# Householder loop in an eigensolver: the shrinking matrix kept from column 0, Q updated on TensorE, norm by GpSimd, columns by ScalarE

## The chip, the cores and the metric

The kernel runs on all eight cores of one Trainium2 chip, four cores on each of two dies. A batch of 128 graphs is split over the cores, 16 graphs each; every core computes the small eigenproblem for itself, so all eight do the same serial work at the start. The metric is the time in microseconds of the slowest core, the median over runs. Below, PE is TensorE, DVE is VectorE, ACT is ScalarE, POOL is GpSimd, SP is SyncE.

## The reference, cut to what matters

```
h = max(layernorm(x), 0);  x = x + L0(h, adj, ...)       # x: 128 x 120 x 512
h = max(layernorm(x), 0);  x = x + L1(h, adj, ...)

L0:  Ln = normalised Laplacian of adj                     # 120 x 120
     _, U = eigh(Ln)                                      # all eigenvectors
     agg = einsum('vn,bvd->bnd', U, features) ...         # two dense layers, a pooled attention
     return einsum('nv,bvd->bnd', U, z) + z
L1:  two row-normalised causal 120 x 120 kernels of h, mixed by a gate, applied to h @ W_V, times W_O
```

`eigh` of a 120 x 120 matrix is needed before any graph can pass through `L0`. The kernel reduces `Ln` to a tridiagonal matrix with 118 Householder steps (gathering the product of the reflections in a matrix Q), finds the eigenvalues by counting signs of pivots, solves for the eigenvectors of the tridiagonal matrix, and multiplies them by Q.

## The kernel before, in words

The program has one instruction stream per engine, written out by hand, with a named semaphore for each value that passes between engines (`hh["y"]`, `hh["u"]` and so on). There is no planner; the order on each engine is the order of the code. It has these stages:

- Start: the Laplacian is built from `adj` and made symmetric (lines L434 to L461).
- The Householder loop: `for j in range(STEPS)`, 118 steps, on PE (from L250), DVE (from L471), ACT (from L369) and POOL (from L202).
- The search for eigenvalues and the solution for eigenvectors (DVE from L543), while PE, ACT and POOL work off the front part of the 16 graphs and the products of weights.
- The graphs, in four groups of four.

In step j the current row `x` (row j of the shrinking matrix, repeated on 120 partitions, in `rowx[j % 2]`) lies in columns j + 1 to 119. The step goes like this, with the profile's name for each value:

- DVE sums the squares of `x` (L479, `hh_c_s`) and takes the same vector as a column by a product with the identity (L481, `hh_c_xsum`). ACT takes the square root (L366, `hh_c_norm`). DVE forms the sign, a mask for a row that is already zero, the reciprocal of the norm, and from them `nbeta`, the negated reflected length (L483 to L498).
- POOL forms `alpha` (first entry plus a nudge, L206), the column `xcol` (L208), the changed first entry of the row, `v0` (L212), and the normalised column `vcn` (L217).
- PE forms `y` = matrix times `xcol` (L256), `p` = matrix times `v` (L260), `r` = `v` times Q (L265); it copies the matrix into PSUM (L268) and adds the two outer products of `u_row` and `vn_row` (L272, L273). ACT brings the sum back to SBUF as `mat_a` (L380). The column `v` comes from DVE (L503).
- DVE forms two products, takes two reciprocals at once (L505 to L509), sums `y` times `x` (L513, `hh_c_vy`), and forms the scalars `cs`, `half`, `vyh`, `nt`, `nh`. ACT scales `y` (L374, `y_scaled`) and the row (L375, `vn_row`). DVE writes the next row (L530) and `u_row` (L533).
- Q is updated off to the side: ACT scales the 120 x 120 `r` by `vcn` (L384, `q_add`), and POOL subtracts it from `qt` (L200).

So each step is a cycle. The next row needs `y`, `y` needs the matrix of the step before, that needs `u_row`, and this is written just after the row. Beside it DVE has 22 instructions a step. All matrix products span 120 output partitions and 120 columns throughout, though the live part shrinks by one a step; the instructions on DVE and ACT do shrink.

PE also runs products of a zero tile (`warm`, L68, 128 x 256 in bf16) that nobody reads: five ahead of the outer products in the first 24 steps and two after, and three behind them. PE's granted clock is 1.00 in the whole loop.

## Time and profile before

| | us |
|---|---|
| median of 3 runs (791.01 to 791.77) | 791.75 |
| the profiled execution's own time | 791.41 |
| its span on the slowest core | 789.6 |
| spans of the eight cores | 786.3 to 789.6 |

The span runs from the first to the last instruction of core 0, and all lines below are of that core. Busy shares over the whole span are PE 91%, DVE 79%, ACT 42%, POOL 26%. They mix the loop, which is serial, with the graphs, where PE is dense, so they do not say what a change in the loop is worth. The loop lies between 9.0 us and about 331 us, 322 us of the span.

Of the page's chain of waits, only the part after about 461 us is told in detail by its longest pieces, all on PE in the graphs. Inside the loop one reads the timeline of a single step instead. A step repeats 118 times with slowly falling sizes.

### The profile page before, as it was taken

Reading aid. Unit: us, or ns where it says so; the run is one execution under the profiler, and the core shown is the slowest. Engines: PE = TensorE matmul, PEld = TensorE weight load, DVE = VectorE, ACT = ScalarE, POOL = GpSimd, SP = SyncE. Lnnn points to the kernel's source line nnn. Section 1 sums busy time; section 2 is a strip of 40 time slices with the busy share of each in tenths; the row PEclk is TensorE's granted clock in tenths of the full one; section 3 lists DMA queues with packets and bytes.
Section 4 is the critical chain, followed back from the end, with each engine's and each line's share of the span. In section 5 each row is a group of like instructions: output and inputs, shape, how many; then the busy total and the mean of one; then the engine's idle time right before and its main releaser. Section 6 shows DMA issues by size and latency. Waiting matters only on the chain. (4 is left out here: it accounts for less than half of the span.)

```text
span 789.6 us, 15388 instructions; the slowest of 8 cores (786.3 to 789.6 us)
## 1 busy us (share of the span) xinstructions
PE 718.1 (91%) x4013; PEld 512.2 (65%) x4013; DVE 623.3 (79%) x4159; ACT 335.5 (42%) x1071; POOL 203.9 (26%) x714
## 2 busy tenths in 40 slices
PE   7999999999999999979874788999999999999897
PEld 5777666666677777746543544677757775776485
DVE  7999999999999999999999857645674567356415
ACT  3444444444444444467670023443343334333221
POOL 3555555555444444442220000000000000000000
PEclk9999999999999999989995899999999999999999
DMA  8700000000000000002000030000012001100101
GB/s 164 200 2 2 2 2 2 2 2 2 2 2 1 2 2 2 2 8 89 13 1 0 1 100 1 2 0 1 1 41 60 1 1 49 52 1 1 50 1 51
DMA packets 11219, 18.06 MB, mean 23 GB/s; under 512 B 2441, under 2 KB 3075, under 8 KB 11131
## 3 DMA queue, kind: packets, MB, share of 16 engines
q1 hardware_dynamic: 11131, 17.07, 8.3%
q8 instruction: 33, 0.54, 0.3%
q14 instruction: 55, 0.45, 0.2%
HBM read 13.14 MB, written 3.93 MB: 22 GB/s over the span
## 5 line engine op out<-in xcount | busy, mean ns | idle before, releaser
L68 PE MATMUL hh_warm<-idle 128*128 128x256 bf16 x737 | 123.4, 278 | 0.0
L68 PEld LDWEIGHTS hh_warm<-idle 128*128 128x128 bf16 x737 | 63.9, 100 | 18.0
L374 ACT ACTIVATE y_scaled<-hh_y,off_and_ab_inv 120x119 f32<-120x119 f32 (+58 forms) x118 | 36.7, 311 | 73.1 <-DVE junk_y L513 73.1
L1445 POOL TENSOR_TENSOR rs<-ve,half_power 120x1 f32<-120x1 f32 x16 | 8.8, 548 | 222.3 <-DVE ve L1802 222.3
L366 ACT ACTIVATE hh_c_norm<-hh_c_s,half_power 120x1 f32<-120x1 f32 x118 | 34.8, 295 | 61.8 <-DVE junk L479 61.8
L272 PE MATMUL hh_matrix<-u_row,vn_row 1*120 1x120 f32 x236 | 54.6, 310 | 5.0 <-DVE u_row L533 2.7
L200 POOL TENSOR_TENSOR qt<-qt,q_add 120x120 f32<-120x120 f32 x118 | 52.7, 447 | 12.9 <-ACT q_add L384 6.2
L256 PE MATMUL hh_y<-mat_a,hh_c_xcol 120*120 120x120 f32 x236 | 55.1, 315 | 0.4 <-POOL hh_c_xcol L208 0.4
L272 PEld LDWEIGHTS hh_matrix<-u_row,vn_row 1*120 1x120 f32 x236 | 33.0, 176 | 34.0 <-DVE u_row L533 34.0
L256 PEld LDWEIGHTS hh_y<-mat_a,hh_c_xcol 120*120 120x120 f32 x236 | 33.5, 180 | 19.0 <-ACT mat_a L380 11.9
L660 DVE SCALAR_TENSOR_TENSOR pivot_table<-q_inv,fold_noff,pivot_table 120x16 f32<-120x16 f32 x236 | 44.2, 229 | 0.0
L268 PE MATMUL hh_matrix<-mat_a,ident 120*120 120x120 f32 x236 | 44.0, 268 | 0.0
L657 DVE RECIPROCAL q_inv<-pivot_table 120x16 f32<-120x16 f32 x236 | 43.6, 226 | 0.1
L273 PE MATMUL hh_matrix<-vn_row,u_row 1*120 1x120 f32 x236 | 43.4, 263 | 0.0
L380 ACT ACTIVATE mat_a<-hh_matrix 120x118 f32<-120x118 f32 (+58 forms) x118 | 25.9, 220 | 39.7 <-PE hh_matrix L273 39.7
L384 ACT ACTIVATE q_add<-hh_r,hh_c_vcn 120x120 f32<-120x120 f32 x118 | 41.8, 355 | 0.0
L1659 ACT ACTIVATE prob<-bank,nmax 128x256 f32<-128x256 f32 x64 | 29.4, 472 | 23.3 <-DVE nmax L1774 23.3
L1697 ACT ACTIVATE z_t<-bank 128x480 f32<-128x480 f32 x32 | 18.0, 575 | 48.7 <-PE bank L1565 24.1
L268 PEld LDWEIGHTS hh_matrix<-mat_a,ident 120*120 120x120 f32 x236 | 33.9, 184 | 0.0
L273 PEld LDWEIGHTS hh_matrix<-vn_row,u_row 1*120 1x120 f32 x236 | 33.6, 180 | 0.0
L1525 PE MATMUL bank<-prob_t,gt 128*120 128x512 f32 x64 | 30.7, 602 | 2.3 <-issue 1.5
L206 POOL TENSOR_TENSOR hh_c_alpha<-row_even,nudges 120x1 f32<-120x1 f32 x59 | 21.9, 370 | 38.7 <-DVE row_even L530 35.0
(496 smaller groups left out, 2045.9 us busy)
## 6 DMA issues: line engine op xcount, KB each, us to landing
front_x<-in_x SPq DMA_DIRECT2D x1, 3840.0 KB, 24.7
x<-in_x SPq DMA_DIRECT2D x16, 240.0 KB, 4.4
out<-x SPq DMA_DIRECT2D x16, 240.0 KB, 2.5
raw<-in_L_gnn_W_lang SPq DMA_DIRECT2D x1, 1024.0 KB, 7.9
raw<-in_L_gnn_W_grav SPq DMA_DIRECT2D x1, 1024.0 KB, 10.1
raw<-in_L_gnn_W_O SPq DMA_DIRECT2D x1, 1024.0 KB, 6.7
raw<-in_L_gnn_W_V SPq DMA_DIRECT2D x1, 1024.0 KB, 5.5
w<-in_L_gnn_W SPq DMA_DIRECT2D x2, 256.0 KB, 26.7
```

The source lines that it names most:

```text
L68: nc.tensor.matmul(bank[:, 0:WARM_COLUMNS], idle[:, 0:P], idle[:, 0:WARM_COLUMNS], start=True, stop=True)
L200: G.tensor_tensor(qt[:, :], qt[:, :], q_add[:, :], ALU.subtract).then_inc(hh["qt"], 1)
L256: nc.tensor.matmul(ps_y[0:N, 0:N], c["xcol"][:, 0:1].to_broadcast([N, N]), mat[:, 0:N], start=True, stop=True).then_inc(hh["y"], 1)
L268: nc.tensor.matmul(ps_m[0:N, 0:N], ident[0:N, 0:N], mat[:, 0:N], start=True, stop=False)
L272: nc.tensor.matmul(ps_m[0:N, 0:N], vn_row[:, :], u_row[:, 0:N], start=False, stop=False)
L273: nc.tensor.matmul(ps_m[0:N, 0:N], u_row[:, :], vn_row[:, 0:N], start=False, stop=True).then_inc(hh["upd"], 1)
L366: A(c["norm"][:, :], c["s2"][:, :], ACT.Sqrt, bias=keep.half_power[0:N, 4:5]).then_inc(hh["norm"], 1)
L374: A(ys[:, rest], ps_y[0:N, rest], ACT.Copy, scale=pair_inv[:, 0:1]).then_inc(hh["ys"], 1)
L384: A(q_add[:, :], ps_r[0:N, 0:N], ACT.Copy, scale=c["vcn"][:, 0:1]).then_inc(hh["qm"], 1)
L657: V.reciprocal(qinv[g][:, 0:per], table[:, i - 1, part[g]]).then_inc(s_inv[g], 1)
L660: V.scalar_tensor_tensor(table[:, i, part[g]], qinv[g][:, 0:per], fold_e2[:, i - 1:i], table[:, i, part[g]], ALU.mult, ALU.add).then_inc(s ...
L1525: last = nc.tensor.matmul(bB[0:N, :], gts[i % 2][:, mc, :], probt[:, mc, :], start=(mc == 0), stop=(mc == MC - 1))
```

## The change

The matrix is turned over at the start: its rows and columns are stored in reverse, so that step j works on columns 0 to 118 - j (`live(j)` = 119 - j of them), and the live part always starts at partition 0 and column 0. With that, products are cut to the live size, with at least 66 output partitions. In the step:

- The matrix Q gets its update on PE: `old_q` copies `qt` into PSUM, `turn_q` adds the outer product of `vn_row` and `r_row`, and ACT copies the live rows back. POOL's subtraction (L200), ACT's scaling into `q_add` (L384) and POOL's `vcn` (L217) are gone.
- The norm is POOL's power with exponent one half; ACT's square root is gone, and with it the loading of its table. DVE's reciprocal of the norm and the forms built on it are gone; `nbeta` is one instruction of the norm and a signed factor `way`.
- ACT makes the sign, `xcol` and the column `v`; DVE makes `alpha`.
- `y` is computed twice, into two PSUM banks; DVE reads one, ACT the other, and ACT's `y_scaled` waits for the second copy and the reciprocals instead of DVE's sum.
- ACT has eight instructions a step instead of five, in the order of the diff: sign, `r_row`, `xcol`, matrix, column, `qt`, `y_scaled`, `vn_row`. POOL has two instead of five.
- PE waits for `vn` ahead of `u`, and for `xcol` ahead of `mat`. The outer products of step j stand at the head of step j + 1 in the code. Warm products number four a step before step 62 and seven from it on.
- After the solves, two copies on ACT turn the vectors back.

```diff
+WARM_STEP = [(1, 0, 2, 1), (2, 0, 3, 2)]
+NARROW_FROM = 62
+FULL_TILE = 66
...
+def live(j):
+
+    return N - 1 - j
+
+
+def tile_rows(rows):
+
+    return max(rows, FULL_TILE)
...
+    u_row, vn_row, r_row = (sb(n, [N, N]) for n in ("u_row", "vn_row", "r_row"))
...
+        ps_y2, ps_q = ps_t, ps_d
...
+                pool.wait_ge(hh["sq"], n)
+                G.tensor_tensor(c["norm"][:, :], c["s2"][:, :], keep.half_power[0:N, 1:2], ALU.pow).then_inc(hh["norm"], 1)
...
+                G.tensor_tensor(rowx[j % 2][:, live(j) - 1:live(j)], c["alpha"][:, :], pivot_pair[:, 0, j:j + 1], ALU.add)\
+                    .then_inc(hh["v0"], 1)
...
-            nc.tensor.transpose(ps_s[0:N, 0:N], mats[1][:, 0:N], ident[0:N, 0:N]).then_inc(s_lp, 1)
+            nc.tensor.matmul(ps_s[0:N, 0:N], mats[1][:, 0:N], qt[:, :], start=True, stop=False)
+            nc.tensor.matmul(ps_s[0:N, 0:N], qt[:, :], mats[1][:, 0:N], start=False, stop=True).then_inc(s_lp, 1)
...
+            def turn_matrix(j):
+
+                rows, left = tile_rows(live(j) - 1), live(j) - 1
+                pe.wait_ge(hh["vn"], j + 1)
+                pe.wait_ge(hh["u"], j + 1)
+                nc.tensor.matmul(ps_m[0:rows, 0:left], vn_row[:, 0:rows], u_row[:, 0:left], start=False, stop=False)
+                nc.tensor.matmul(ps_m[0:rows, 0:left], u_row[:, 0:rows], vn_row[:, 0:left], start=False, stop=True)\
+                    .then_inc(hh["upd"], 1)
+
+            def old_q(j):
+
+                rows = tile_rows(live(j))
+                nc.tensor.matmul(ps_q[0:rows, 0:N], ident[0:N, 0:rows], qt[:, :], start=True, stop=False)
+
+            def turn_q(j):
+
+                rows = tile_rows(live(j))
+                pe.wait_ge(hh["r_row"], j + 1)
+                nc.tensor.matmul(ps_q[0:rows, 0:N], vn_row[:, 0:rows], r_row[:, :], start=False, stop=True)\
+                    .then_inc(hh["q_new"], 1)
...
+                before_u, before_q, before_y, after_r = WARM_STEP[j >= NARROW_FROM]
+
+                if j:
+                    old_q(j - 1)
+                    warm(before_u)
+                    turn_matrix(j - 1)
+                    warm(before_q)
+                    turn_q(j - 1)
+                    warm(before_y)
+                pe.wait_ge(hh["xcol"], n)
                 if j:
                     pe.wait_ge(hh["mat"], j)
-                pe.wait_ge(hh["xcol"], n)
-                nc.tensor.matmul(ps_y[0:N, 0:N], c["xcol"][:, 0:1].to_broadcast([N, N]), mat[:, 0:N],
-                                 start=True, stop=True).then_inc(hh["y"], 1)
+                xcol, rest = c["xcol"][:, 0:1].to_broadcast([N, N]), slice(0, live(j))
+                nc.tensor.matmul(ps_y[0:N, rest], xcol, mat[:, rest], start=True, stop=True).then_inc(hh["y"], 1)
+                nc.tensor.matmul(ps_y2[0:N, rest], xcol, mat[:, rest], start=True, stop=True).then_inc(hh["y_again"], 1)
 
...
+                vcol = vcols[j % 2][:, 0:1].to_broadcast([N, FULL_TILE])
+                nc.tensor.matmul(ps_p[0:FULL_TILE, rest], vcol, mat[:, rest], start=True, stop=True).then_inc(hh["p"], 1)
+                rows, left = tile_rows(live(j) - 1), live(j) - 1
+                nc.tensor.matmul(ps_m[0:rows, 0:left], ident[0:N, 0:rows], mat[:, 0:left], start=True, stop=False)
...
+                nc.tensor.matmul(ps_r[0:FULL_TILE, 0:N], vcol, qt[:, :], start=True, stop=True).then_inc(hh["r"], 1)
+                warm(after_r)
+            old_q(STEPS - 1)
+            turn_matrix(STEPS - 1)
+            turn_q(STEPS - 1)
...
+            pe.wait_ge(s_turned, 2)
+            nc.tensor.transpose(ps_c[0:N, 0:N], z_turned[:, :], ident[0:N, 0:N]).then_inc(s_tp, 1)
...
+            def sign_of_first(j):
+
+                act.wait_ge(hh["x"], j + 1)
+                A(c["sign"][:, :], rowx[j % 2][:, live(j) - 1:live(j)], ACT.Sign, bias=keep.half_power[0:N, 4:5]).then_inc(hh["sign"], 1)
...
+            def row_for_q(j):
+
+                act.wait_ge(hh["r"], j + 1)
+                A(r_row[0:1, :], ps_r[0:1, 0:N], ACT.Copy, scale=-1.0).then_inc(hh["r_row"], 1)
+
+            def take_matrix(j):
+
+                left = live(j) - 1
+                act.wait_ge(hh["upd"], j + 1)
+                A(mat[0:left, 0:left], ps_m[0:left, 0:left], ACT.Copy).then_inc(hh["mat"], 1)
+
+            def take_q(j):
+
+                act.wait_ge(hh["q_new"], j + 1)
+                A(qt[0:live(j), :], ps_q[0:live(j), 0:N], ACT.Copy).then_inc(hh["qt"], 1)
...
+                sign_of_first(j)
+                if j:
+                    row_for_q(j - 1)
+                act.wait_ge(hh["xsum"], n)
+                A(c["xcol"][:, :], c["xsum"][:, :], ACT.Identity, bias=nudges[:, live(j) - 1:live(j)]).then_inc(hh["xcol"], 1)
+                if j:
+                    take_matrix(j - 1)
+                act.wait_ge(hh["nbeta"], n)
+                act.wait_ge(hh["xcol"], n)
+                A(vcols[j % 2][:, :], ident[0:N, live(j) - 1:live(j)], ACT.Identity, bias=c["xcol"][:, 0:1],
+                  scale=pivot_pair[:, 0, j:j + 1]).then_inc(hh["vcol"], 1)
+                if j:
+                    take_q(j - 1)
+
+                act.wait_ge(hh["rcp"], n)
+                act.wait_ge(hh["y_again"], n)
+                A(ys[:, rest], ps_y2[0:N, rest], ACT.Copy, scale=pair_inv[:, 0:1]).then_inc(hh["ys"], 1)
+                act.wait_ge(hh["v0"], n)
+                A(vn_row[0:1, rest], rowx[j % 2][0:1, rest], ACT.Copy, scale=pair_inv[0:1, 1:2]).then_inc(hh["vn"], 1)
...
+            nc.scalar.activation(z_turned[:, 0:HALF_N], outward[:, HALF_N:N], ACT.Copy).then_inc(s_turned, 1)
+            nc.scalar.activation(z_turned[:, HALF_N:N], outward[:, last_half::-1], ACT.Copy).then_inc(s_turned, 1)
...
-                rest = slice(j + 1, N)
+                rest, head = slice(0, live(j)), slice(live(j) - 1, live(j))
                 x, nxt = rowx[j % 2], rowx[1 - j % 2]
-                first = x[:, j + 1:j + 2]
-                off, ab = pivot_pair[:, 0, j:j + 1], pivot_pair[:, 1, j:j + 1]
+                first = x[:, head]
...
                 dve.wait_ge(hh["sq"], n)
...
+                V.scalar_tensor_tensor(c["mask"][:, :], first, first, c["s2"][:, :], ALU.mult, ALU.is_ge).then_inc(hh["mask"], 1)
+                V.tensor_scalar(c["alpha"][:, :], first, NUDGE, None, ALU.add)
                 dve.wait_ge(hh["sign"], n)
...
+                V.tensor_scalar(c["minus"][:, :], c["sign"][:, :], -2.0, None, ALU.mult).then_inc(hh["minus"], 1)
+                dve.wait_ge(hh["mask"], n)
+                V.scalar_tensor_tensor(c["s2m"][:, :], c["mask"][:, :], HUGE, c["s2"][:, :], ALU.mult, ALU.add)
+                dve.wait_ge(hh["minus"], n)
+                V.scalar_tensor_tensor(c["way"][:, :], c["mask"][:, :], c["minus"][:, 0:1], c["sign"][:, :],
+                                       ALU.mult, ALU.add).then_inc(hh["way"], 1)
                 dve.wait_ge(hh["norm"], n)
...
+                dve.wait_ge(hh["way"], n)
+                V.scalar_tensor_tensor(nbeta, c["norm"][:, :], NUDGE, c["way"][:, :], ALU.max, ALU.mult).then_inc(hh["nbeta"], 1)
...
                 dve.wait_ge(hh["nbeta"], n)
...
+                V.scalar_tensor_tensor(ab, c["alpha"][:, :], nbeta, c["s2m"][:, :], ALU.mult, ALU.add).then_inc(hh["ab"], 1)
+                dve.wait_ge(hh["ab"], n)
                 V.reciprocal(pair_inv[:, :], pivot_pair[:, :, j]).then_inc(hh["rcp"], 1)
...
-                V.scalar_tensor_tensor(c["nh"][:, :], ps_p[0:N, j + 1:j + 2], c["half"][:, 0:1], c["vyh"][:, :],
+                V.scalar_tensor_tensor(c["nh"][0:1, :], ps_p[0:1, head], c["half"][0:1, 0:1], c["vyh"][0:1, :],
```

DVE inside step 64 (live size 55), from the sign or mask to the two reciprocals, before the change. `off_and_ab` holds the two values that are inverted together, `hh_c_s` is the sum of squares, `hh_c_s2m` the same made huge for a masked row:

```order
L483 TENSOR_SCALAR hh_c_sign<-row_even 120x1
L487 SCALAR_TENSOR_TENSOR hh_c_mask<-row_even,hh_c_s 120x1
L490 TENSOR_TENSOR hh_c_s2sign<-hh_c_s,hh_c_sign 120x1
L492 RECIPROCAL hh_c_inv<-hh_c_norm 120x1
L493 TENSOR_TENSOR hh_c_nsign<-hh_c_norm,hh_c_sign 120x1
L495 TENSOR_SCALAR hh_c_turn<-hh_c_mask 120x1
L496 SCALAR_TENSOR_TENSOR hh_c_s2m<-hh_c_mask,hh_c_s 120x1
L498 SCALAR_TENSOR_TENSOR hh_c_nbeta<-hh_c_s2sign,hh_c_inv,hh_c_nsign 120x1
L503 SCALAR_TENSOR_TENSOR v_column_even<-ident,hh_c_nbeta,hh_c_xcol 120x1
L505 SCALAR_TENSOR_TENSOR off_and_ab<-hh_c_alpha,hh_c_nbeta,hh_c_s2m 120x1
L507 TENSOR_TENSOR off_and_ab<-hh_c_turn,hh_c_nbeta 120x1
L509 RECIPROCAL off_and_ab_inv<-off_and_ab 120x2
```

and the same place after it, where `off_and_ab<-hh_c_norm,hh_c_way` is `nbeta`:

```order
L545 SCALAR_TENSOR_TENSOR hh_c_mask<-row_even,hh_c_s 120x1
L546 TENSOR_SCALAR hh_c_alpha<-row_even 120x1
L548 TENSOR_SCALAR hh_c_minus<-hh_c_sign 120x1
L550 SCALAR_TENSOR_TENSOR hh_c_s2m<-hh_c_mask,hh_c_s 120x1
L552 SCALAR_TENSOR_TENSOR hh_c_way<-hh_c_mask,hh_c_minus,hh_c_sign 120x1
L556 SCALAR_TENSOR_TENSOR off_and_ab<-hh_c_norm,hh_c_way 120x1
L559 SCALAR_TENSOR_TENSOR off_and_ab<-hh_c_alpha,off_and_ab,hh_c_s2m 120x1
L561 RECIPROCAL off_and_ab_inv<-off_and_ab 120x2
```

Twelve instructions became eight. Between `nbeta` and the reciprocals stood three (the column, the product `ab`, the product `off`), and one is left.

PE over one whole step before the change, from `y` on (`hh_warm` is a warm product):

```order
L256 MATMUL hh_y<-mat_a,hh_c_xcol 120x120
L260 MATMUL hh_p<-mat_a,v_column_even 120x120
L265 MATMUL hh_r<-qt,v_column_even 120x120
L268 MATMUL hh_matrix<-mat_a,ident 120x120
L68 MATMUL hh_warm<-idle 128x256 x2
L272 MATMUL hh_matrix<-u_row,vn_row 120x120
L273 MATMUL hh_matrix<-vn_row,u_row 120x120
L68 MATMUL hh_warm<-idle 128x256 x3
```

and after it, step 63, from `y` to the warm products ahead of the next `y` (`lap_t` holds the second `y`, `lap_d` the new Q):

```order
L289 MATMUL hh_y<-mat_a,hh_c_xcol 120x56
L290 MATMUL lap_t<-mat_a,hh_c_xcol 120x56
L294 MATMUL hh_p<-mat_a,v_column_odd 66x56
L296 MATMUL hh_matrix<-mat_a,ident 66x55
L300 MATMUL hh_r<-qt,v_column_odd 66x120
L81 MATMUL hh_warm<-idle 128x256 x2
L265 MATMUL lap_d<-qt,ident 66x120
L81 MATMUL hh_warm<-idle 128x256 x2
L258 MATMUL hh_matrix<-u_row,vn_row 66x55
L259 MATMUL hh_matrix<-vn_row,u_row 66x55
L271 MATMUL lap_d<-r_row,vn_row 66x120
L81 MATMUL hh_warm<-idle 128x256 x3
```

Six products of 120 x 120 became nine. Six of these have the live width (56 or 55 columns here), three still have 120 columns. The product for Q stands between the outer products and the next `y`, with three warm products behind it.

## Rows read from the trace of the kernel before

**Rows 1.** Windows of core 0: loop steps 0 to 23, 24 to 61, 62 to 117, and the rest:
```profile
core 0: us, PE busy (x) PEld busy (x) DVE busy (x) ACT busy (x) POOL busy (x), PEclk, DMA share, GB/s
9.34:81.64 72.30, 68.84 (x475) 50.20 (x474) 69.88 (x601) 33.59 (x119) 36.88 (x120) 1.00 0.36 84
81.64:185.96 104.32, 100.40 (x648) 71.26 (x648) 101.44 (x951) 51.04 (x190) 57.24 (x191) 1.00 0.01 2
185.96:328.58 142.62, 138.32 (x935) 101.18 (x935) 137.66 (x1378) 67.48 (x275) 67.55 (x276) 1.00 0.01 2
```

**Rows 2.** Timeline, steps 64 and 65 (start, duration, engine, line):
```profile
191.29 0.20 DVE L479 SCALAR_TENSOR_TENSOR junk<-row_even 120x55 f32<-120x55 f32 x1
...
192.12 0.21 DVE L498 SCALAR_TENSOR_TENSOR hh_c_nbeta<-hh_c_s2sign,hh_c_inv,hh_c_nsign 120x1 f32<-120x1 f32 x1
...
192.37 0.24 DVE L503 SCALAR_TENSOR_TENSOR v_column_even<-ident,hh_c_nbeta,hh_c_xcol 120x1 f32<-120x1 f32 x1
...
192.93 0.22 DVE L513 SCALAR_TENSOR_TENSOR junk_y<-hh_y,row_even 120x55 f32<-120x55 f32 x1
...
193.55 0.28 DVE L530 SCALAR_TENSOR_TENSOR row_odd<-row_even,hh_c_nt,y_scaled 120x55 f32<-120x55 f32 x1
...
193.93 0.20 DVE L479 SCALAR_TENSOR_TENSOR junk<-row_odd 120x54 f32<-120x54 f32 x1
194.05 0.28 PEld L272 LDWEIGHTS hh_matrix<-u_row,vn_row 1*120 1x120 f32 x2 [0.26 <-DVE u_row L533]
...
194.76 0.21 ACT L380 ACTIVATE mat_a<-hh_matrix 120x54 f32<-120x54 f32 x1 [0.30 <-PE hh_matrix L273]
...
195.03 0.47 PE L256 MATMUL hh_y<-mat_a,hh_c_xcol 120*120 120x120 f32 x2
...
195.56 0.21 DVE L513 SCALAR_TENSOR_TENSOR junk_y<-hh_y,row_odd 120x54 f32<-120x54 f32 x1
```

**Rows 3.** GpSimd's power between two DVE instructions, in the graphs:
```profile
497.74 0.15 DVE L1802 TENSOR_SCALAR ve<-mv 120x1 f32<-120x1 f32 x1
...
498.55 0.16 DVE L1804 SCALAR_TENSOR_TENSOR sh<-mv,rs 120x1 f32<-120x1 f32 x1 [0.66 <-POOL rs L1445]
```

**Rows 4.** Step 16, with five warm products ahead of the outer products:
```profile
57.63 0.25 DVE L479 SCALAR_TENSOR_TENSOR junk<-row_even 120x103 f32<-120x103 f32 x1
...
57.88 0.28 PEld L272 LDWEIGHTS hh_matrix<-u_row,vn_row 1*120 1x120 f32 x2 [0.21 <-DVE u_row L533]
...
59.40 0.27 DVE L513 SCALAR_TENSOR_TENSOR junk_y<-hh_y,row_even 120x103 f32<-120x103 f32 x1
```

**Rows 5.** Step 112, live size 7:
```profile
315.55 0.15 DVE L479 SCALAR_TENSOR_TENSOR junk<-row_even 120x7 f32<-120x7 f32 x1
...
317.24 0.17 DVE L513 SCALAR_TENSOR_TENSOR junk_y<-hh_y,row_even 120x7 f32<-120x7 f32 x1
```

**Rows 6.** One product of a single column, just behind the loop:
```profile
332.07 0.36 PE L277 MATMUL hh_warm<-mat_a,ident 120*120 120x1 f32 x2
```

**Rows 7.** Fifty warm products in a row, behind the search:
```profile
435.79 5.45 PEld L68 LDWEIGHTS hh_warm<-idle 128*128 128x128 bf16 x50
```

**Rows 8.** Step 1, POOL's subtraction and DVE's `off`:
```profile
13.74 0.44 POOL L200 TENSOR_TENSOR qt<-qt,q_add 120x120 f32<-120x120 f32 x1
13.78 0.41 DVE L507 TENSOR_TENSOR off_and_ab<-hh_c_turn,hh_c_nbeta 120x1 f32<-120x1 f32 x1
```

**Rows 9.** After the solves: the turned-back vectors ready, and where DVE uses them:
```profile
447.35 0.27 ACT L408 ACTIVATE z_back<-hh_warm 120x120 f32<-120x120 f32 x1 [0.85 <-PE hh_warm L347]
...
451.22 0.34 DVE L836 SCALAR_TENSOR_TENSOR ut_i<-z_back,scal,ident 120x120 f32<-120x120 f32 x1
```

**Rows 10.** GpSimd's power beside DVE's instructions of the search:
```profile
339.06 0.58 POOL L1063 TENSOR_TENSOR front_rstd<-front_eps,half_power 120x1 f32<-120x1 f32 x1
...
339.58 0.38 DVE L660 SCALAR_TENSOR_TENSOR pivot_table<-q_inv,fold_noff,pivot_table 120x16 f32<-120x16 f32 x2
```

**Rows 11.** Window of the search in which PE has little to do (columns of rows 1):
```profile
420.00:424.00 4.00, 2.10 (x6) 1.23 (x6) 3.83 (x16) 0.00 (x0) 0.00 (x0) 0.50 0.01 2
```

105 lines of the change are left out of this document (25 added, 80 removed).

## The prediction

> **What bounds the kernel now.** I read the windows by stage first, then the timeline of single steps, because the shares of the whole span mix the serial loop with the dense graphs. The loop takes 72.3 us for steps 0 to 23, 104.3 for 24 to 61 and 142.6 for 62 to 117 [rows 1]: 3.01, 2.75 and 2.55 us a step, about 322 us in all. In each stage PE and DVE are both busy for 95% or more of the time [rows 1]. The reader is not to take that as two bounds: PE's share is padded by warm products, and DVE's records overlap. What counts is which chain ends last inside a step.
>
> In step 64 I count from DVE's sum of squares, s2, at 191.29 [rows 2]. `nbeta` starts 0.83 later, `junk_y` 1.64 later, the next row 0.62 behind that, the next s2 another 0.38: 2.64 us. Two chains end at `junk_y`. DVE's own runs from `nbeta` through the column, `ab`, `off` and the reciprocals: 0.81. The other runs through PE: the outer products start 0.12 after s2, ACT takes the matrix at 0.83, `y` starts at 1.10, and `junk_y` follows at 1.63 (step 65, same rows). They end within 0.06 us of each other, `y` being ready at 1.57 (1.10 plus 0.47). So a cut in only one chain would give nothing; the change cuts both.
>
> **DVE's chain.** Three terms.
> - s2 to `nbeta`. The square root on ACT, a reciprocal and two forms go; POOL's power comes. In the graphs, DVE ends at 497.89 (497.74 plus 0.15), the power runs, and DVE goes on at 498.55: 0.66 from end to start [rows 3]. The sum of s2 ends 0.20 after its start (0.25 at 103 columns, 0.15 at 7) [rows 2, 4, 5]. So `nbeta` starts at 0.86 in place of 0.83: a loss of 0.03. Beside the power DVE makes the mask, `alpha`, `minus`, `s2m` and `way`; they hide in it, and I bound what sticks out by 0.05.
> - `nbeta` to `junk_y`. Three instructions stood between `nbeta` and the reciprocals, one is left. `nbeta` becomes a form with an immediate, which I take at the 0.15 of DVE's form in [rows 3]; a dependent starts 0.04 behind (192.33 to 192.37 [rows 2]). `ab` at 0.19, its 0.21 and the same 0.04 give the reciprocals at 0.44, `junk_y` 0.09 later: 0.53 in place of 0.81.
> - `junk_y` to the next s2. ACT's `y_scaled` now starts early, but DVE's seven scalars stand in the same order. I count nothing, with 0.05 a step as the upper end of a gain and zero as the lower.
>
> DVE would thus reach `junk_y` at 0.20 + 0.66 + 0.53 = 1.39 in the middle, at 1.44 in step 16 and at 1.34 in step 112. Before, it was 1.64, 1.77 and 1.69 [rows 2, 4, 5]. The whole of this, 0.25, 0.33 and 0.35, is what DVE allows.
>
> **PE's chain.** It allows less.
> - Step 16: the five warm products hold the outer products until 0.25 after s2 [rows 4], where step 65 has 0.12 [rows 2]. One stands there now: 0.13 saved. Columns fall from 120 to 102, worth perhaps 0.03. 1.77 becomes 1.61.
> - Step 65: four passes of the two outer products and two of `y`. A product of one column ends after 0.36 [rows 6], one of 120 after 0.47 [rows 2], so at 55 columns each of two ends comes 0.05 sooner: 0.10. The passes start 0.10 apart, since two loads of 0.18 take 0.28 [rows 2]. If that stays, nothing more is saved. If it falls in proportion to the 66 loaded columns of 120, three gaps give 0.14. So `junk_y` at 1.39 to 1.53; I take 1.42, as the columns of the moving side shrink as well. Saved: 0.21.
> - Step 112: ends 0.20 sooner, gaps up to 0.14, so 1.35 to 1.49. But on PE the product for Q and three warm products now stand ahead of `y`. `turn_q` waits for ACT's `r_row`, the second ACT instruction from the row's end, 0.10 before s2 (193.83 in [rows 2]): at 0.27 each, the length of ACT's copies of 120 columns in [rows 9], it is ready 0.45 after s2. `turn_q` takes 0.2, two passes, the warm products 0.3, as 50 loads took 5.45 [rows 7], and `y` starts at 0.97 or later, with 0.43 to `junk_y`: 1.40. I take 1.45 and 0.24 saved.
>
> The Trainium skill (TensorE: Matmul & The Clock Gate, LDWEIGHTS (loading the stationary operand)) says that a weight load costs its columns over 1.2 GHz: 100 ns at 120 and, by an estimate from it, 55 at 66. The 0.10 between passes agrees at 120. By that rule step 65 would stand at the better end, 1.39.
>
> Where is `p`? The column leaves ACT at about `nbeta` plus 0.45, as DVE's did at 0.25 plus 0.24 [rows 2]; `p` follows as before and is needed by `nh` only 0.4 after `junk_y`. ACT has eight instructions. In the late stage it spent 67.48 us on 275, 0.245 each [rows 1], so 1.96 us of a step of 2.3: room, though little. Between `nbeta` and the row (0.53 + 0.62 = 1.15) it must make the column, Q and `y_scaled`: 0.19 + 3 x 0.245 = 0.93.
>
> **Other edits.** POOL's subtraction blocked `off` in the first steps: 0.41 against 0.15, the reciprocals late by 0.27 [rows 8]; four steps, 1.1 us. The start gets one more product and loses an addition: plus 0.3, under the 0.47 of a product in [rows 2]. The two copies behind the solves delay `z_back` by some 0.6, twice its 0.27 and a start; it is ready at 447.62 and used at 451.22 [rows 9], so nothing, with 3 us of cover. The table load that goes lay beside the start.
>
> **The sum.** 24 x 0.16 = 3.8; 38 x 0.21 = 8.0; 56 x 0.24 = 13.4; first steps 1.1; start -0.3: 26.0 us. The graphs shift as a block. The profiled execution's own 791.4 gives 765.4; the median of the runs lies 0.3 above it, so 765.7.
>
> **Ends of the range.** If DVE alone bounds: 24 x 0.33 + 38 x 0.25 + 56 x 0.35 + 1.1 = 38.1, and 0.05 a step on the row adds 5.9: 748. If narrow columns bring nothing on PE: 24 x 0.13 + 1.1 = 4.2 less 0.3: 788.
>
> **The rivals.**
> - *PE or ACT holds the step.* Passes stay 0.10 apart, nine products instead of six and warm products fill PE, or ACT's queue delays the matrix. Gain 1 to 15 us, 776 to 790. For it: PE's busy share, and ACT's 1.96 of 2.3. Against it: PE's share holds 5 to 8 warm products of 0.1 that now number 4 to 7, and the narrow products are cheaper. Chance 0.20.
> - *DVE alone bounds.* Under 755. For it: PE loads can run ahead now that `vn` and `xcol` are waited for first. Chance 0.12.
> - *Slower: the power and DVE lock each other out.* The power would be on the path of all 118 steps. In step 1 a DVE product of two columns in SBUF took 0.41 beside POOL's subtraction of 120 columns [rows 8]. If the power of 0.58 [rows 10], from 0.28 after s2, held the mask, `minus`, `s2m` and `way` until it ended at 0.86, these would need another 0.55, `nbeta` would start at 1.41, and `junk_y` at 1.94: 0.30 later than before in step 64, 0.2 in the others. 118 x 0.25 is 29 us: 820. It decides where `nbeta` starts over 1.1 after s2. Against it: beside such a power DVE went on at its rhythm in the search [rows 10], 0.38 for two forms. Chance 0.06. The Trainium skill states this lock (SBUF — State Buffer, section on the two separate sides): a GpSimd instruction and a VectorE one with two inputs in SBUF exclude each other for the whole instruction. [Rows 8] fit that rule, [rows 10] do not.
> - *Slower: the clock.* With PE at 2.10 of 4 us the granted clock was 0.50 [rows 11]. In the loop it was 1.00 [rows 1]. At half of it the six passes on the chain alone cost 0.6 us a step; over the 56 late steps that is 34 us on top of the forecast, 800; it decides once the clock is low for over 43 steps (26 over 0.6). Chance 0.04.
>
> **How the numbers follow.** Forecast 755 to 776: 0.58; the rivals 0.20, 0.12, 0.06, 0.04. Faster by over 0.2% (1.6 us, about what a measurement of this kernel can tell from no change) is 0.58 + 0.12 + 0.18 = 0.88; within it 0.03, from the weak end of the first rival; slower 0.09. The range 749 to 787 leaves out the slower cases and some of the far tail below.
>
> **What will show it.** Right: steps of about 2.80, 2.54 and 2.31 us in the three stages; `nbeta` at 0.85 to 0.95 after s2 and `junk_y` 0.53 behind it or later; where later, released by PE's `y`; POOL's power at 0.55; clock 1.00 in the loop; nothing changed behind it. Wrong: power longer than 0.7 or `way` starting behind its end; `y` waiting for the warm products or `xcol`; `y_scaled` releasing the row; a step over 2.6 us late in the loop.

## The result: 779.0 us, half of the gain that was forecast

| | before | changed |
|---|---|---|
| median, us | 791.57 (4 runs) | 779.01 (778.37 to 801.3, 4 runs) |
| ratio, 95% interval | | 0.984 (0.982 to 0.986) |
| span of the profiled execution | 789.6 | 777.2 |
| steps 0 to 23, us | 72.30 [rows 1] | 69.25 |
| steps 24 to 61 | 104.32 | 101.57 |
| steps 62 to 116 and the start of 117 | 142.62 | 135.94 |

The kernel is 12.6 us faster; forecast were 26.0. In some executions, of the kernel before too, two or more cores show a lower clock and the time is longer: the run at 801.3 is one and is not compared, and where such runs are half or more of an experiment's, its lowest time is given beside the median. From the page of the changed kernel:

```profile
span 777.2 us, 16171 instructions; the slowest of 8 cores (773.6 to 777.2 us)
...
PE 705.5 (91%) x4699; PEld 538.3 (69%) x4699; DVE 596.8 (77%) x3688; ACT 415.6 (53%) x1425; POOL 128.0 (16%) x360
...
L216 POOL TENSOR_TENSOR hh_c_norm<-hh_c_s,half_power 120x1 f32<-120x1 f32 x118 | 64.7, 549 | 178.8 <-DVE junk L538 178.8
```

PE has 686 more instructions and is busy for 13 us less, because they are narrow. DVE loses 26 us of work and ACT gains 80. The windows of the three stages, as in [rows 1] (the third ends with the norm of step 117, so it holds 55 steps, here and before: a late step took 2.59 us before, and takes 2.47 now):

```profile
9.26:78.51 69.25, 63.91 (x521) 51.77 (x522) 64.25 (x505) 51.32 (x190) 17.72 (x48) 1.00 0.41 87
78.51:180.08 101.57, 96.62 (x838) 75.28 (x839) 93.67 (x801) 78.69 (x305) 28.05 (x76) 1.00 0.01 2
180.08:316.02 135.94, 135.24 (x1374) 121.81 (x1375) 124.57 (x1158) 103.41 (x441) 40.59 (x110) 1.00 0.01 2
```

The clock is 1.00 in all three. The gains are 3.0, 2.8 and 6.7 us, where 4.9 (with the first steps), 8.0 and 13.4 were forecast; behind the loop nothing moved (789.6 less 328.58 is 461.0 us, 777.2 less 316.02 is 461.2). So the middle stage gave a third of its forecast, the others half or more. One step shows why. The timeline of the changed kernel, step 65 (start, duration, engine, line), to be read against [rows 2]:

```profile
187.79 0.20 DVE L538 SCALAR_TENSOR_TENSOR junk<-row_odd 120x54 f32<-120x54 f32 x1
...
188.07 0.55 POOL L216 TENSOR_TENSOR hh_c_norm<-hh_c_s,half_power 120x1 f32<-120x1 f32 x1 [1.43 <-DVE junk L538]
...
188.32 0.15 DVE L550 SCALAR_TENSOR_TENSOR hh_c_s2m<-hh_c_mask,hh_c_s 120x1 f32<-120x1 f32 x1
...
188.43 0.22 DVE L552 SCALAR_TENSOR_TENSOR hh_c_way<-hh_c_mask,hh_c_minus,hh_c_sign 120x1 f32<-120x1 f32 x1
...
188.76 0.16 DVE L556 SCALAR_TENSOR_TENSOR off_and_ab<-hh_c_norm,hh_c_way 120x1 f32<-120x1 f32 x1
...
188.81 0.38 PE L289 MATMUL hh_y<-mat_a,hh_c_xcol 120*120 120x54 f32 x2
188.95 0.39 ACT L427 ACTIVATE v_column_odd<-ident,hh_c_xcol,off_and_ab 120x1 f32<-120x1 f32 x1 [0.28 <-DVE off_and_ab L556]
188.95 0.24 DVE L559 SCALAR_TENSOR_TENSOR off_and_ab<-hh_c_alpha,off_and_ab,hh_c_s2m 120x1 f32<-120x1 f32 x1
...
189.31 0.21 DVE L565 SCALAR_TENSOR_TENSOR junk_y<-hh_y,row_odd 120x54 f32<-120x54 f32 x1
...
189.39 0.32 PE L294 MATMUL hh_p<-mat_a,v_column_odd 120*66 120x54 f32 x2
...
189.59 0.15 DVE L571 SCALAR_TENSOR_TENSOR hh_c_vyh<-hh_c_vy,off_and_ab_inv 120x1 f32<-120x1 f32 x1
...
189.83 0.20 DVE L577 SCALAR_TENSOR_TENSOR hh_c_nh<-hh_p,hh_c_half,hh_c_vyh 1x1 f32<-1x1 f32 x1
...
189.97 0.26 DVE L582 SCALAR_TENSOR_TENSOR row_even<-row_odd,hh_c_nt,y_scaled 120x54 f32<-120x54 f32 x1
...
190.33 0.20 DVE L538 SCALAR_TENSOR_TENSOR junk<-row_even 120x53 f32<-120x53 f32 x1
```

From s2 at 187.79: `nbeta` (L556) 0.97 later (forecast 0.86), `junk_y` 1.52 (forecast 1.42), the row 0.66 behind it (forecast 0.62), the next s2 0.36 behind that. The power ends at 188.62, but `nbeta` starts 0.14 later, and not 0.03 as the round trip of [rows 3] implies. `way` ends at 188.65, 0.11 before `nbeta`. And `nh`, which waits for `vyh` and then for `p`, starts 0.12 behind the end of `p` (189.71) and 0.09 behind that of `vyh` (189.74).

### The profile page after: what moved, and what is told of

It reads as the page before. It is cut to its first block and busy times, and to the rows that moved or that the text cites. A ratio compares the mean times of both kernels' runs of the same rounds, so it can differ in the third digit from the quotient of the medians.

```text
span 777.2 us, 16171 instructions; the slowest of 8 cores (773.6 to 777.2 us)
## 1 busy us (share of the span) xinstructions
PE 705.5 (91%) x4699; PEld 538.3 (69%) x4699; DVE 596.8 (77%) x3688; ACT 415.6 (53%) x1425; POOL 128.0 (16%) x360
## 5 line engine op out<-in xcount | busy, mean ns | idle before, releaser
L216 POOL TENSOR_TENSOR hh_c_norm<-hh_c_s,half_power 120x1 f32<-120x1 f32 x118 | 64.7, 549 | 178.8 <-DVE junk L538 178.8
L258 PEld LDWEIGHTS hh_matrix<-u_row,vn_row 120*66 120x66 f32 (+26 forms) x236 | 26.8, 146 | 28.1 <-issue 14.3
L271 PE MATMUL lap_d<-r_row,vn_row 120*66 120x120 f32 (+27 forms) x236 | 45.4, 274 | 0.0
L258 PE MATMUL hh_matrix<-u_row,vn_row 120*118 120x118 f32 (+58 forms) x236 | 36.6, 235 | 9.6 <-DVE u_row L585 5.4
L289 PE MATMUL hh_y<-mat_a,hh_c_xcol 120*120 120x119 f32 (+58 forms) x236 | 43.8, 266 | 0.8 <-ACT hh_c_xcol L422 0.5
L290 PE MATMUL lap_t<-mat_a,hh_c_xcol 120*120 120x119 f32 (+58 forms) x236 | 43.8, 266 | 0.0
L265 PE MATMUL lap_d<-qt,ident 120*66 120x120 f32 (+27 forms) x236 | 43.5, 265 | 0.0
L434 ACT ACTIVATE y_scaled<-lap_t,off_and_ab_inv 120x119 f32<-120x119 f32 (+58 forms) x118 | 36.7, 311 | 8.2 <-PE lap_t L290 4.0
L422 ACT ACTIVATE hh_c_xcol<-hh_c_xsum,nudges 120x1 f32<-120x1 f32 x118 | 34.4, 292 | 6.9 <-DVE junk_x L540 2.7
L259 PE MATMUL hh_matrix<-vn_row,u_row 120*118 120x118 f32 (+58 forms) x236 | 35.4, 231 | 0.0
L296 PE MATMUL hh_matrix<-mat_a,ident 120*118 120x118 f32 (+58 forms) x236 | 35.4, 230 | 0.0
```

What stands on the lines that cost most here:

```text
L216: G.tensor_tensor(c["norm"][:, :], c["s2"][:, :], keep.half_power[0:N, 1:2], ALU.pow).then_inc(hh["norm"], 1)
L258: nc.tensor.matmul(ps_m[0:rows, 0:left], vn_row[:, 0:rows], u_row[:, 0:left], start=False, stop=False)
L265: nc.tensor.matmul(ps_q[0:rows, 0:N], ident[0:N, 0:rows], qt[:, :], start=True, stop=False)
L271: nc.tensor.matmul(ps_q[0:rows, 0:N], vn_row[:, 0:rows], r_row[:, :], start=False, stop=True)\
L289: nc.tensor.matmul(ps_y[0:N, rest], xcol, mat[:, rest], start=True, stop=True).then_inc(hh["y"], 1)
L290: nc.tensor.matmul(ps_y2[0:N, rest], xcol, mat[:, rest], start=True, stop=True).then_inc(hh["y_again"], 1)
```

## The experiments

One table first, since it tells more than a median: the starts of the norm in steps 0, 24, 62 and 117 of each profiled execution give three stage lengths (for `norm_act` and `q_behind_y` ScalarE's sign was used). The changed kernel was run twice, and its stages repeat within 0.13 us.

| kernel | median us | ratio to before (95%) | stages, us |
|---|---|---|---|
| changed | 779.01 | 0.984 (0.982 to 0.986) | 69.25, 101.57, 135.94 |
| changed_again | 778.60 | 0.985 (0.983 to 0.988) | 69.24, 101.52, 135.81 |
| way_first | 789.10, lowest 781.88 | 0.992 (0.988 to 0.995) | 70.08, 102.31, 137.94 |
| nh_from_y | 783.77, lowest 776.70 | 0.985 (0.980 to 0.991) | 69.26, 100.54, 134.79 |
| full_loads | 798.36, lowest 794.26 | 1.005 (1.001 to 1.009) | 70.18, 104.85, 146.85 |
| no_warm_y | 800.49, lowest 793.36 | 1.010 (1.006 to 1.013) | 69.21, 101.55, 150.36 |
| swap | 775.90 | 0.979 (0.975 to 0.983) | 69.14, 100.36, 134.15 |
| one_wait | 772.46 | 0.975 (0.971 to 0.978) | 68.91, 99.63, 131.94 |
| no_q | 798.65 | 1.006 (1.003 to 1.010) | 69.19, 101.50, 151.54 |
| norm_act | 786.84 | 0.993 (0.990 to 0.996) | 70.26, 102.99, 141.20 |
| u_first | 777.57 | 0.983 (0.982 to 0.984) | 68.23, 101.54, 135.85 |
| one_row | 782.25 | 0.991 (0.988 to 0.994) | 69.11, 101.53, 139.21 |
| few_waits | 776.67 | 0.982 (0.981 to 0.983) | 70.01, 101.33, 132.85 |
| q_behind_y | 811.67 | 1.026 (1.025 to 1.028) | 75.55, 109.83, 154.20 |
| ab_two_waits | 783.65 | 0.990 (0.989 to 0.992) | 70.12, 102.30, 138.45 |
| both | 770.78 | 0.974 (0.973 to 0.975) | 67.56, 98.80, 131.96 |
| both_y | 774.88 | 0.979 (0.978 to 0.981) | 69.26, 99.93, 132.68 |
| p_first | 774.53 | 0.983 (0.978 to 0.987) | 68.82, 100.05, 133.72 |
| late_first | 773.42 | 0.978 (0.975 to 0.981) | 67.46, 99.63, 133.75 |

Where a lowest time stands beside the median, the stages are the better measure. Unless a step is named, a gain or loss is against the changed kernel.

### What releases nbeta

**way_first.** `alpha` and `s2m` go behind `way`.

> VectorE makes mask, minus and way first and puts alpha and s2m behind them, inside the wait for the power; nothing else differs from the changed kernel. Theory A (the chain mask, minus, way releases nbeta, 0.11 us behind way's end, and not the power): nbeta moves from 0.97 us after s2 to about 0.87 in the middle of the loop, a gain of 0.08 to 0.11 us in each of 118 steps where VectorE holds the step, so 8 to 12 us less than the changed kernel's 779.0: 767 to 771, a ratio to the kernel before of 0.969 to 0.974. Theory B (GpSimd's power releases nbeta, its way to VectorE being 0.14 us long in the loop): nbeta stays 0.14 behind the power's end, 778 to 780, ratio 0.984. Theory C (TensorE holds junk_y): nbeta moves, junk_y does not, 777 to 780.

No theory forecast a loss of 3 us. `way` did not move forward. Timeline, step 65:

```profile
189.19 0.14 DVE L547 TENSOR_SCALAR hh_c_minus<-hh_c_sign 120x1 f32<-120x1 f32 x1
...
189.44 0.22 DVE L550 SCALAR_TENSOR_TENSOR hh_c_way<-hh_c_mask,hh_c_minus,hh_c_sign 120x1 f32<-120x1 f32 x1
```

With `s2m` gone from between them, the wait for the mask and the wait for `minus` both stand on `way`. It now starts 0.11 behind the end of `minus` (189.33), though the mask had ended before; in the changed kernel `way` waits for `minus` alone and starts 0.04 behind it, the median of 118 steps. So the edit did not test what it should: it added a second wait, and that second wait is the first sign of its price.

**swap, one_wait, norm_act.**

```diff
 # swap
-                dve.wait_ge(hh["norm"], n)
                 dve.wait_ge(hh["way"], n)
+                dve.wait_ge(hh["norm"], n)
 # one_wait: alpha moved behind way; nbeta waits for norm only
+                dve.wait_ge(hh["way"], n)
+                V.tensor_scalar(c["alpha"][:, :], first, NUDGE, None, ALU.add)
                 dve.wait_ge(hh["norm"], n)
-                dve.wait_ge(hh["way"], n)
 # norm_act: POOL makes alpha and xcol; ACT, behind the sign:
+                A(c["norm"][:, :], c["s2"][:, :], ACT.Sqrt, bias=keep.half_power[0:N, 4:5]).then_inc(hh["norm"], 1)
```

> The form nbeta waits first for way and then for the power; the changed kernel waits for the power first and then for way. Nothing else differs. Theory A (an instruction with two waits gets the first as a wait of its own on VectorE's queue, and when that one ends last it costs some 0.1 us more): nbeta at 0.03 to 0.06 us behind the power's end instead of 0.14, so 0.86 to 0.90 after s2 where it was 0.97, and 8 to 12 us less than the changed kernel's 779.0 where VectorE holds the step: 768 to 771. Theory B (the semaphore needs 0.14 us from GpSimd to VectorE): nbeta stays at 0.97, 778 to 780. Theory C (way releases nbeta, 0.11 behind its end): also 778 to 780, told from B by the next run.

> alpha moves behind way and carries the wait for it, so that nbeta waits for the power alone; way starts some 0.06 us sooner. Theory A (two waits on nbeta cost 0.1 us): nbeta at 0.86 to 0.90 us after s2, 768 to 772. Theory B (0.14 us from the power's end to nbeta whatever the waits): 0.97, 778 to 780. Theory C (way releases nbeta): nbeta moves with way, to about 0.91, 772 to 775.

> The norm by ScalarE's square root again, alpha and the nudged sum xcol on GpSimd as in the kernel before; all else as in the changed kernel. nbeta then no longer waits 0.55 us for a power but for the chain mask, minus, s2m, way. Theory A (the power sets nbeta at 0.97 after s2): nbeta at 0.85 to 0.90, junk_y follows by as much until TensorE's y holds it, since ScalarE's matrix copy is later by one instruction: 770 to 778. Theory B (ScalarE's queue, one instruction longer ahead of r_row and the matrix, delays y by 0.2 us): 785 to 800.

`swap` gained 3 us and `one_wait` 6.3, with `nbeta` at 0.94 and 0.91. The timeline of `swap` in a middle step (s2 at 186.45):

```profile
186.74 0.55 POOL L216 TENSOR_TENSOR hh_c_norm<-hh_c_s,half_power 120x1 f32<-120x1 f32 x1 [1.43 <-DVE junk L538]
...
187.10 0.22 DVE L552 SCALAR_TENSOR_TENSOR hh_c_way<-hh_c_mask,hh_c_minus,hh_c_sign 120x1 f32<-120x1 f32 x1
...
187.39 0.16 DVE L556 SCALAR_TENSOR_TENSOR off_and_ab<-hh_c_norm,hh_c_way 120x1 f32<-120x1 f32 x1
```

Only the order of the two waits differs. Now `nbeta` starts 0.10 behind the end of the power (187.29), which is awaited second, and 0.07 behind the end of `way` (187.32). The order counts, as theory A says, but it brings 0.03 a step and not 0.08, since `way` and the power end only 0.03 apart. The timeline of `one_wait`:

```profile
187.28 0.20 DVE L538 SCALAR_TENSOR_TENSOR junk<-row_even 120x53 f32<-120x53 f32 x1
...
187.56 0.55 POOL L216 TENSOR_TENSOR hh_c_norm<-hh_c_s,half_power 120x1 f32<-120x1 f32 x1 [1.43 <-DVE junk L538]
...
187.87 0.21 DVE L551 SCALAR_TENSOR_TENSOR hh_c_way<-hh_c_mask,hh_c_minus,hh_c_sign 120x1 f32<-120x1 f32 x1
...
188.12 0.15 DVE L554 TENSOR_SCALAR hh_c_alpha<-row_even 120x1 f32<-120x1 f32 x1
188.19 0.15 DVE L556 SCALAR_TENSOR_TENSOR off_and_ab<-hh_c_norm,hh_c_way 120x1 f32<-120x1 f32 x1
```

`alpha`, whose only wait is for `way`, starts 0.04 behind its end (188.08); `nbeta` starts 0.07 behind the start of `alpha`. That distance is 0.070 to 0.073 in all 118 steps, about that of neighbours without a wait between them (`cs` to `half`, 0.07), while the distance to the power's end goes from 0.07 to 0.14. So `nbeta` follows `alpha`, and through it `way`, and stands 0.11 behind the end of `way` (188.19 less 188.08) just as in the changed kernel. The gain of `one_wait` is not the price of the wait: it is that `alpha` no longer stands ahead of `minus` and `way`, which end 0.06 sooner. Theory C foretold it, 0.91 and 772 to 775. What a single wait for the power would cost here is hidden by `alpha` and not shown.

`norm_act` shows the other side. Timeline of a middle step:

```profile
188.14 0.29 ACT L424 ACTIVATE hh_c_norm<-hh_c_s,half_power 120x1 f32<-120x1 f32 x1
...
188.48 0.21 DVE L555 SCALAR_TENSOR_TENSOR hh_c_way<-hh_c_mask,hh_c_minus,hh_c_sign 120x1 f32<-120x1 f32 x1
...
188.80 0.16 DVE L559 SCALAR_TENSOR_TENSOR off_and_ab<-hh_c_norm,hh_c_way 120x1 f32<-120x1 f32 x1
...
189.07 0.22 DVE L563 SCALAR_TENSOR_TENSOR off_and_ab<-hh_c_alpha,off_and_ab,hh_c_s2m 120x1 f32<-120x1 f32 x1
```

Here the norm is there at 188.43, before `way` even starts, and still `nbeta` comes 0.11 behind the end of `way` (188.69). So in the changed kernel too, `way` released `nbeta` and the power did not. And `ab`, which in this kernel has a second wait, met long before, starts 0.11 behind `nbeta` instead of 0.03. As a whole the kernel is 8 us slower than the changed one, as theory B has it: with the root ahead of `r_row` on ACT, `turn_q` came later on PE, and `y` behind it started 1.32 us after s2 (187.90 to 189.22) instead of 1.02.

**ab_two_waits** adds that second wait alone.

```diff
+                dve.wait_ge(hh["sign"], n)
                 dve.wait_ge(hh["nbeta"], n)
                 V.scalar_tensor_tensor(ab, c["alpha"][:, :], nbeta, c["s2m"][:, :], ALU.mult, ALU.add).then_inc(hh["ab"], 1)
```

> One added wait and nothing else: in the changed kernel, ab waits for the sign (which was there long ago) ahead of its wait for nbeta. Theory A (a second wait costs an instruction that depends on its own engine about 0.08 us, even where it was met long before: ab then starts 0.11 behind nbeta's end, as in the kernel with the norm on ScalarE, and not 0.03): 0.08 us in the steps where VectorE holds junk_y, some 94 of 118, so 6 to 8 us more, 785 to 787, ratio 0.991 to 0.995. Theory B (a wait that is met costs nothing): 778.5 to 779.5, ab 0.03 behind nbeta's end.

A wait that was met long before cost 5.0 us (783.65 against 778.60 of `changed_again` on the same chip), and 4.3 by the three stages; some 1.4 of these lie in single long steps (last section). Timeline, late in the loop:

```profile
301.71 0.16 DVE L556 SCALAR_TENSOR_TENSOR off_and_ab<-hh_c_norm,hh_c_way 120x1 f32<-120x1 f32 x1
...
301.99 0.22 DVE L560 SCALAR_TENSOR_TENSOR off_and_ab<-hh_c_alpha,off_and_ab,hh_c_s2m 120x1 f32<-120x1 f32 x1
...
302.24 0.17 DVE L562 RECIPROCAL off_and_ab_inv<-off_and_ab 120x2 f32<-120x2 f32 x1
```

`ab` starts 0.12 behind `nbeta`'s end (0.04 in the changed kernel), its dependent 0.53 behind `nbeta`'s start instead of 0.47. Theory A's mechanism holds; its 0.08 was 0.06 on the chain, and the kernel stayed under its 785 to 787.

### Which of two waits should come first

**u_first** undoes one part of the change: TensorE waits for `u_row`, then for `vn_row`. **both** is `one_wait` with `u_first`.

```diff
-                pe.wait_ge(hh["vn"], j + 1)
                 pe.wait_ge(hh["u"], j + 1)
+                pe.wait_ge(hh["vn"], j + 1)
```

> Before the outer products TensorE waits for u_row and then for vn_row, as in the kernel before; the changed kernel waits in the other order. Theory A (the order of the two waits makes the outer products start 0.22 us after s2 where they started at 0.12): they start at 0.12 again, y 0.1 sooner, and steps 0 to 23, where y releases junk_y, shorten by up to 0.1 each: 2 us, 776 to 778; nothing behind, where VectorE holds. Theory B (a late wait that stands alone costs more than one on the instruction itself): 779 to 783. Theory C (the order is not it): 778 to 780, outer products at 0.22.

> alpha carries the wait for way (772.5 alone) and TensorE waits for u_row first (777.6 alone, 1.4 under the changed kernel, all of it in steps 0 to 23). Theory A (the two terms are on different chains and add up, and in steps 0 to 23 VectorE's earlier nbeta now counts as well): 769 to 771.5. Theory B (behind step 24 the earlier products bring nothing and in the first steps another wait takes over): 771.5 to 773.

Step 17 (102 columns) of the changed kernel, then of `u_first`:

```profile
58.23 0.30 DVE L585 SCALAR_TENSOR_TENSOR u_row<-row_even,hh_c_nh,hh_p 1x103 f32<-1x103 f32 x1
...
58.46 0.25 DVE L538 SCALAR_TENSOR_TENSOR junk<-row_odd 120x102 f32<-120x102 f32 x1
...
58.65 0.26 PEld L258 LDWEIGHTS hh_matrix<-u_row,vn_row 120*102 120x102 f32 x2 [0.41 <-ACT vn_row L436]
...
60.15 0.27 DVE L565 SCALAR_TENSOR_TENSOR junk_y<-hh_y,row_odd 120x102 f32<-120x102 f32 x1
```

```profile
57.64 0.30 DVE L585 SCALAR_TENSOR_TENSOR u_row<-row_even,hh_c_nh,hh_p 1x103 f32<-1x103 f32 x1
...
57.87 0.25 DVE L538 SCALAR_TENSOR_TENSOR junk<-row_odd 120x102 f32<-120x102 f32 x1
...
57.99 0.26 PEld L258 LDWEIGHTS hh_matrix<-u_row,vn_row 120*102 120x102 f32 x2 [0.31 <-DVE u_row L585]
...
59.50 0.27 DVE L565 SCALAR_TENSOR_TENSOR junk_y<-hh_y,row_odd 120x102 f32<-120x102 f32 x1
```

With `u` second the load of the outer products starts 0.12 behind its end (58.53), with `u` first 0.05 (57.94). (The first view names `vn_row` as what released the load, but that had ended at 58.20.) `junk_y` falls from 1.69 to 1.63 after s2, and the first stage from 69.25 to 68.23 while the two others stay within 0.1: that stage is PE's, the later ones are not. Theory A holds. In `both` the pieces add up, as its theory A has it: 67.56 in the first stage, and 770.8 in all. It beats both kernels, by 20.7 us over the one before.

**both_y, few_waits, p_first, late_first** try the same order elsewhere; `few_waits` stands on `one_wait`, the others on `both`.

```diff
 # both_y: junk_y
-                dve.wait_ge(hh["y"], n)
                 dve.wait_ge(hh["v0"], n)
+                dve.wait_ge(hh["y"], n)
 # p_first: nh (few_waits: nt, then p; and the next row waits for ys alone)
-                dve.wait_ge(hh["vyh"], n)
                 dve.wait_ge(hh["p"], n)
+                dve.wait_ge(hh["vyh"], n)
 # late_first: p_first, y on PE, and y_scaled on ACT
-                pe.wait_ge(hh["xcol"], n)
                 if j:
                     pe.wait_ge(hh["mat"], j)
+                pe.wait_ge(hh["xcol"], n)
...
+                act.wait_ge(hh["y_again"], n)
                 act.wait_ge(hh["rcp"], n)
-                act.wait_ge(hh["y_again"], n)
```

> As the kernel before it in this list, and junk_y waits first for v0 and then for y, which ends last in most steps. Theory A (the late wait on the instruction itself saves 0.03 to 0.05 us): 765 to 769. Theory B (junk_y follows the reciprocals in VectorE's own order): same time as that kernel within 1 us.

> On top of the kernel in which alpha carries the wait for way (772.5): nh waits for nt, which ends behind vyh, in place of vyh, and the next row for y_scaled alone. Theory A (a second wait costs 0.07 to 0.1 us wherever an instruction has one): the row 0.05 to 0.08 us sooner behind nh, 6 to 9 us in all, 764 to 767. Theory B (p releases nh, and the row follows nh by VectorE's own order, so the second wait is covered): 771 to 773.

> On top of the kernel called both (770.8): nh waits first for p, which ends last, and then for vyh. Theory A (of an instruction's two waits the first is a wait of its own on the queue and passes its end on after some 0.04 us, the second one, on the instruction, only after 0.12; so the one that ends last belongs first): nh 0.04 to 0.05 us behind p's end where it was 0.12 to 0.13, the row with it until y_scaled releases it, 0.04 to 0.08 a step, 765 to 767. Theory B (PE to VectorE takes 0.12 in either place): 770 to 772, nh at 0.12 behind p.

> As the kernel before it, and TensorE's y waits first for the matrix and then for xcol, ScalarE's y_scaled first for y and then for the reciprocals. Theory A (the same rule on TensorE: y at 0.05 behind the matrix's end, not 0.13 to 0.17): y 0.08 us sooner, which counts in steps 0 to 30 where y releases junk_y, 2 us less than the kernel before it, 763 to 765. Theory B (the load of y cannot be prepared until both are there, or warm products hold it): within 0.5 us of the kernel before it.

`both_y` lost 4.1 us where theory A had a gain. Step 16 of it (the late `y` second), then step 17 of `both` (`y` first):

```profile
57.25 0.42 PE L289 MATMUL hh_y<-mat_a,hh_c_xcol 120*120 120x103 f32 x2
...
57.79 0.27 DVE L565 SCALAR_TENSOR_TENSOR junk_y<-hh_y,row_even 120x103 f32<-120x103 f32 x1
```

```profile
59.37 0.42 PE L289 MATMUL hh_y<-mat_a,hh_c_xcol 120*120 120x102 f32 x2
...
59.83 0.26 DVE L565 SCALAR_TENSOR_TENSOR junk_y<-hh_y,row_odd 120x102 f32<-120x102 f32 x1
```

`junk_y` follows `y`'s end by 0.12 against 0.04. The rule that fits every case so far: of two waits, the signal awaited first passes after some 0.04, the one awaited second after 0.10 to 0.12. `late_first` has it on PE: the load of `y` starts 0.05 behind the matrix's end (58.49), where it is 0.11 in `p_first`, and its first stage is 1.36 us shorter. Its second edit, on ACT, was not run alone.

```profile
58.23 0.26 ACT L407 ACTIVATE mat_a<-hh_matrix 102x102 f32<-102x102 f32 x1
...
58.54 0.28 PEld L289 LDWEIGHTS hh_y<-mat_a,hh_c_xcol 120*120 120x120 f32 x2 [0.20 <-ACT mat_a L407]
```

But `p_first` lost 3.8 us against `both` by the same rule, which I had applied to one signal only. Its rows:

```profile
189.65 0.32 PE L294 MATMUL hh_p<-mat_a,v_column_even 120*66 120x53 f32 x2
...
189.85 0.15 DVE L571 SCALAR_TENSOR_TENSOR hh_c_vyh<-hh_c_vy,off_and_ab_inv 120x1 f32<-120x1 f32 x1
...
189.92 0.15 DVE L573 TENSOR_TENSOR hh_c_nt<-hh_c_vy,hh_c_cs 120x1 f32<-120x1 f32 x1
...
190.11 0.20 DVE L577 SCALAR_TENSOR_TENSOR hh_c_nh<-hh_p,hh_c_half,hh_c_vyh 1x1 f32<-1x1 f32 x1
```

`p` ends at 189.97, `vyh` at 190.00. Now `vyh` is awaited second and passes at 190.11. `few_waits` lost 4.2 us against `one_wait`: it puts `nt` first, and `nh` starts 0.04 behind the end of `nt`, which comes 0.07 later than that of `vyh`. The second wait of the row, taken away there, had cost nothing: it hides behind `nh`. None of the last four expectations came true: `both_y`, `few_waits` and `p_first` had gains or nothing in all their theories, and `late_first` gained 1.1 us on `p_first`, between its two. No kernel here gets below the 0.12 of `p` without paying elsewhere.

### Which engine holds the step

**nh_from_y, full_loads, no_warm_y, no_q.** Each is the changed kernel with one edit: `nh` reads `ps_y`, so that it has one wait, and the wait for `p` goes to `u_row`; `FULL_TILE = 120`; `WARM_STEP = [(1, 0, 0, 1), (2, 0, 0, 2)]`; the calls of `old_q`, `turn_q`, `take_q` and `row_for_q` inside the loop gone.

> The 1x1 form nh takes its element from the product y (ready before junk_y) where the changed kernel takes it from p, and the wait for p stands ahead of u_row; the value of nh is thus another, the work is the same. Theory A (the column costs 0.39 us on ScalarE, so p ends late and holds nh, and through it the next row): nh starts 0.06 us sooner behind nt and the row with it, 0.04 to 0.07 us a step, 5 to 8 us in all: 771 to 774, ratio 0.974 to 0.978. Theory B (p's lateness is hidden by y_scaled, which releases the row): 777 to 780, ratio 0.982 to 0.985.

> Loads of 120 columns where the changed kernel narrows them to the live rows (66 at the least); the moved sides stay narrow. Theory A (TensorE no longer holds the step, VectorE does): under 0.03 us a step, 779 to 782, ratio 0.984 to 0.988. Theory B (narrow loads are what keeps TensorE off the path, 0.05 to 0.1 us for each of some three gaps from step 62 on): 56 steps by 0.15 to 0.3, so 787 to 796, ratio 0.995 to 1.005.

> No warm products between the product for Q and y (2 in steps 0 to 61, 3 behind them before). Theory A (y waits for the matrix from ScalarE, the warm products only fill that wait): same time, 778 to 781, the granted clock still 1.00 in the loop. Theory B (they hold y by 0.05 to 0.1 us): 768 to 773. Theory C (without them the granted clock falls in the loop): 790 or more, with steps over 2.6 us late.

> Inside the loop the update of Q is left out: old_q, turn_q, ScalarE's r_row and its copy of Q; the product for r stays. Theory A (VectorE's chain alone sets the step since the change): 776 to 779, and nbeta, junk_y and nh stand where they were. Theory B (TensorE's and ScalarE's share for Q delays the matrix, the column or y): steps shorter by 0.05 to 0.15 us, 762 to 773; with the products gone the granted clock may fall instead, which the rows would show.

`nh_from_y` is worth 2.2 us (1.0 and 1.2 in the later stages, none in the first): between the theories. `full_loads` costs 15 us by its stages, 10.9 of them in the late one, where PE then leaves no gap, and in a step of 53 columns `y` started 1.31 us after s2. Theory B holds: narrow loads keep PE off the path. `no_q` has its first two stages within 0.07 of the changed kernel, and in its step of 54 columns `nbeta` stood at 0.97 and `junk_y` at 1.52 as here: the work for Q costs these stages nothing. Nor do the warm products ahead of `y`: `no_warm_y` has 69.21 and 101.55 there. Late, neither can be compared, since the clock falls, as theory C of `no_warm_y` and the last words of theory B of `no_q` allowed. Windows of the late stage of `full_loads`, `no_q` and `no_warm_y`, in this order:

```profile
185.00:331.00 146.00, 145.85 (x1367) 141.10 (x1365) 127.53 (x1147) 101.98 (x438) 40.24 (x109) 1.00 0.01 2
```

```profile
180.00:330.00 150.00, 145.70 (x1141) 113.34 (x1139) 123.89 (x1142) 88.44 (x326) 40.19 (x110) 0.83 0.01 2
```

```profile
180.00:330.00 150.00, 143.11 (x1207) 121.68 (x1204) 124.69 (x1154) 104.38 (x440) 40.78 (x110) 0.87 0.01 2
```

**one_row, q_behind_y.** The outer products read `[0:1, ...]` of their two tiles; `turn_q` goes behind the two `y` (on top of `one_wait`).

> The two outer products of the matrix read one row of u_row and vn_row, as in the kernel before, not 120 of which 119 are zero. Theory A (the load and product of one row start sooner behind u_row or end sooner): y sooner by 0.05 to 0.1 us, 1 to 2 us from steps 0 to 23 alone, 777 to 778. Theory B (rows cost TensorE nothing): 778 to 780. Theory C (a load of one row lowers the granted clock or cannot run ahead): 785 or more.

> On top of the kernel in which alpha carries the wait for way: turn_q stands behind the two products y instead of ahead of them. Theory A (turn_q and the warm products ahead of y hold it in some steps): y at 0.95 to 1.0 us after s2 instead of 1.03, and in steps 0 to 23 junk_y sooner; 769 to 772. Theory B (turn_q between y and p delays p by some 0.1 to 0.2 us, and through nh the row): 778 to 790.

`one_row` lost 3.2 us, all late, at a full clock: none of its theories. Step 111 of the changed kernel has L258, L259 and the product behind them at 301.73, 301.81 and 301.93; `one_row` in a step of the same size had them at 305.11, 305.25 and 305.44, and `y` followed the matrix later. Why a load of one row spaces them wider is open. `q_behind_y` lost 39 us, and B was right in sign alone: what it delayed was `y_scaled`, which stands behind the copy of Q on ACT and waited for `turn_q`; the row followed `y_scaled` by 0.03, the median of its steps.

> The changed kernel itself once more, beside the others on one chip, as the base of their differences: 778 to 780 under every theory.

## Why the forecast was half right

- **Which chains, and that both are cut.** Right. The clock at 1.00, the power at 0.55 in all 118 steps and the part behind the loop came as forecast. The first four steps gained 0.26 each (2.96 us where 3.22 stood), where the forecast has 0.16 and 0.27 together. Of the start's 0.3 nothing can be said: the first s2 came at 9.01 before, at 8.82 in the changed kernel and at 8.37 in `changed_again`.
- **s2 to `nbeta`, "0.86 in place of 0.83", with "what sticks out" of `way` "bounded by 0.05".** This step failed. `nbeta` stood at 1.06, 0.97 and 0.92 in steps 17, 65 and 111. The power was not late: in step 65 it ended 0.83 after s2, and the 0.03 of [rows 3] on top give 0.86. What failed is that the forms beside it "hide in it". `way` ended 0.03 behind the power, and as the signal awaited second it was passed on after 0.11; a form with one wait takes 0.03 to 0.04. So 0.11 stuck out. In the middle stage that turned the 1.42 of the forecast into 1.52: 38 x 0.10 = 3.8 us of the 5.2 missing there, an estimate from step 65. Two edits give a part back: the other order of the waits 0.03 a step (`swap`, 3 us), and `alpha` moved from ahead of `way` to behind it 0.06 (`one_wait`, 6.3 us).
- **PE in step 16, "1.61".** 1.69 was seen one step on. The 0.12 to the outer products was read where `u` was awaited first [rows 2], and the change swaps the waits, as the diff shows. `u_first` gave 1.63 and 1.0 us. That the change lets loads run ahead, which I held for the rival of a bound on DVE, was the reverse of the truth.
- **PE later, "1.42" and "1.45".** In step 111, 1.47 was seen. That this is near 1.45 is luck: it was DVE's 0.92 plus 0.55, with `y` over at 1.39, where the forecast had DVE at 1.34 and PE's `y` as the last. (Its 2.55 us for a late step divide the time of 55 steps by 56.) And the term 56 x 0.24 was read at step 112 alone: 0.22 was saved there (1.69 to 1.47), but 0.12 in step 65 (1.64 to 1.52). In step 65, 1.52 was DVE's 0.97 plus 0.55, while `y` was over at 189.19, 0.12 before `junk_y`. The gaps did shrink with the loads: at 66 columns the products stand 0.12 apart (301.81 and 301.93), with `full_loads` 0.21 (195.22 and 195.43). The Trainium skill (TensorE: Matmul & The Clock Gate, LDWEIGHTS (loading the stationary operand)) puts a load at its columns over 1.2 GHz; two loads to a product give, by an estimate from it, 0.11 and 0.20. The trace agrees.
- **`nbeta` to `junk_y`, "0.53".** 0.55: right.
- **`junk_y` to the next s2, "0 to 0.05" gained.** Wrong in sign: some 0.03 lost in step 65 and 0.04 in step 111. I had the column leave ACT 0.45 behind `nbeta`; with a scale and a bias of its own for each partition it took 0.39 and left after 0.58, so `p` released `nh`. Here too the second wait counts: `p` ended 0.03 before `vyh`, and yet it is the 0.12 behind `p` that `nh` shows. `nh_from_y`, which takes both the wait and `p` away, prices it at 2.2 us.
- **The rivals.** PE or ACT as the bound of the later steps fell with `no_q`, and PE would have been it with full loads. The lock of POOL and DVE, 820 us, is out: in step 65 `s2m`, with two inputs in SBUF, ran from 188.32 to 188.47, inside the power's 188.07 to 188.62, and took its usual 0.15. The Trainium skill (SBUF — State Buffer, section on the two separate sides) has the two exclude each other for the whole instruction; these rows do not show it. ([Rows 10] were weak evidence: the power there had 0.06 left when the form shown began.)

Of the 13.4 us missing, 8 came back in `both` (778.6 to 770.8). `p` was worth 2.2 in the changed kernel; whether that would add to `both` no run shows. If it does, some 3 us are open, otherwise some 5.

## What to carry to other kernels

Count the waits of each instruction on the critical chain. A second one, even if met long before, cost 0.07 to 0.08 us here behind the signal that ended last (0.11 to 0.12 where one wait had 0.04). Await first what ends last, but check by how much: that helps fully only if the other signal, now second, ends 0.08 us sooner, and with 0.03 between them it brought 0.03. Look as well for an independent instruction that stands ahead of a short chain: moving `alpha` behind `way` brought twice what the order of the waits did. A latency read off a trace holds only for the same number and order of waits. When two chains end together, a slower column on a side engine comes up as the next wait.

## What the hardware showed that was not expected

- One wait on VectorE's own result: the next starts 0.03 to 0.04 behind it. Two waits: 0.04 behind the signal awaited first, 0.10 to 0.12 behind the one awaited second; on TensorE, from the signal's end to the start of the load, 0.05 and 0.12.
- ScalarE's form on 120 x 1 took 0.29 with a bias per partition, and 0.39 with a scale per partition as well.
- In nearly every kernel some 7 to 15 steps of the loop are 0.1 to 0.4 us longer than their neighbours, where VectorE stands still and waits for nothing that the trace shows. Step 26 of the changed kernel:

```profile
85.64 0.26 DVE L565 SCALAR_TENSOR_TENSOR junk_y<-hh_y,row_even 120x93 f32<-120x93 f32 x1 [0.26 <-issue]
```

They sum up to some 2.5 us in the changed kernel and 2.9 before, so they explain nothing of the 12.6 us. Between the experiments they do count: 1.5 us in `one_wait`, 1.7 in `both`, 3.9 in `ab_two_waits`, so up to 1.4 us of a difference from the changed kernel can be theirs. They move to other steps when instructions are moved or added; two steps are only to be compared away from them. What causes them is open.
